# A decoder kernel: top-32 selection from three of each segment's eight, the tie check on GpSimd, activation tables loaded by hand

## The chip, the cores and the metric

The kernel runs on one core of a Trainium2 chip. The metric is the device time of one execution in microseconds (us); lower is better. The engines are named as in the profile: PE (TensorE matmul) and PEld (its weight load), DVE (VectorE), ACT (ScalarE), POOL (GpSimd) and SP (SyncE, which here only issues DMAs). A q behind an engine's name (DVEq) is its sequencer: register and branch instructions.

## The reference

For four batches of 256 tokens with 128 channels the reference computes three layers in a row. The change touches the second and the third.

```
x = LN(x + mamba(x))                                  # layer 1
scores = Q K^T / sqrt(32)                             # layer 2: [4, 4 heads, 256, 1601]
topv, topi = top_k(scores, 32)
attn = scatter(softmax(topv)); c_t = mean_heads(attn) @ V
x = LN(x + LN(film, s4d and feed-forward of (x, c_t)))
logits = x @ router_w.T + router_b                    # layer 3: 8 experts, 2 per token
topk_w, topk_idx = top_k(softmax(logits), 2); topk_w /= sum(topk_w)
out = sum_e w_e * (gelu(x @ w1[e].T + b1[e]) @ w2[e].T + b2[e]); x = LN(x + out)
```

## The kernel before

All instructions and semaphores are written by hand, one program per engine (`block.sync`, `gpsimd`, `scalar`, `tensor`, `vector`), and every engine works through its own queue in order. Layer 1 (0 to about 249 us) is a state-space scan. Then one loop over g does layers 2 and 3: g counts the 32 pairs of a tile t (128 tokens, eight of them, R = 2 per batch) and a head k (four), `t, k = divmod(g, NH)`. In step g each engine does its part of head g and of earlier tiles:

- PE makes the scores of head g + 2 (`scores`, L913) in PSUM, ACT copies them to SBUF (`evacuate`, L665 and L667).
- DVE reads the 1601 scores of a row in 28 segments of 57 (the last of 62) and keeps each segment's eight largest in `cand` (`segment_max`, MAX8, L1357). `largest(g)` then finds the row's 32 largest among those 224: MAX8 gives the first eight (L1370), MATCH_REPLACE8 strikes them out (L1372, its values loaded by a MATCH_VALUE_LOAD of the same line), MAX8 gives the next eight (L1376), four MAX8 and three MATCH_REPLACE8 in all. Behind each of the seven stand some segments of head g + 1 (`next_chunk`), so that DVE has work while a result comes out of its pipeline. When DVE is done with a head it raises `top_found`.
- ACT then counts with one Sign activation how many scores lie below and above the 32nd value (`count`, L678). `ties(t)` (DVE, L1389 and L1390) puts a penalty where the 31st and the 32nd value are equal. POOL adds count and penalty to `flag` (L511), SP moves the 128 x 4 flags to one partition by DMA (L362), and DVE's `checked(t)` reduces and compares them (L1410 to L1414), loads the answer into a register (L1415) and branches: a head with a flagged row is selected again from all 1601 scores (`exact`: ten passes over 1601 columns, eight MAX8 and MATCH_REPLACE8 among them). No instruction of `exact` is in this trace. Behind the branch DVE writes `ngmax` (L1425) and `etop` (L1426).
- The softmax goes over to ACT and back: Exp of `etop` (`exp_top`, L684), sum on DVE (L1383), Ln (`log_sums`, L689), `ebias` on POOL (L515), then Exp over all 1601 columns for each head (`exponents`, L695). DVE masks the result (`masked`, L1433). POOL adds the four heads (L522, L525, L527, 1601 columns each); PE transposes the sum (L981) and multiplies by V (L987), with ACT copying in between (L705, L712).
- The rest of layer 2 and layer 3 of batch b run as `tail(b, i)`, i = -1 to 8, spread over the steps g behind it (`tails_at`). Its experts (PE L1064 and L1075, Gelu on ACT L731, DVE L1531) fall on tiles 4 and 6 and, for the last two batches, behind the last tile. The router's two weights come from the difference of the two largest logits: Exp on ACT (L752), then on DVE 1 + e, the reciprocal and a product (L1507 to L1509), the one-hot rows (L1511, L1512) and their sum `wd` (L1513), for which the experts' sums L1531 wait.

Where k = 0, DVE does `largest(g)` of the new tile first and then `checked(t - 1)`; ACT does `count` of the last head first; POOL does `flag`. Where k = 1, ACT does in this order: `exp_top`, the router's Exp (if tail step 5 falls there), the scores' copy, at times the queries' copies (L602, L604), `log_sums` and two `exponents`.

ScalarE holds one set of functions at a time. In the kernel before, the compiler puts an ACT_TABLE_LOAD ahead of each activation whose function isn't in the set that it takes to be loaded; Copy, Identity, Sign and Abs are in every set. The line of such a load is that of the activation behind it.

## Time and profile before

| | us |
|---|---|
| three runs | 1237.95, 755.28, 757.46 (median 757.46) |
| the profiled execution | 757.84 |
| its span, first to last instruction | 756.0 |
| layer 1 | 0 to about 249 |
| the eight tiles of layer 2, with layer 3 of batches 0 and 1 | 249 to 640 |
| the rest | 640 to 756 |

The span is the trace's own time; what the run takes beyond it (1.84 us) lies around it. A step's own time is read from the trace between the starts of two instructions, and what holds the end is read from the chain of work that ended last. The mean clock that TensorE was granted is 0.829 of 2.4 GHz.

### The profile page before, as it was taken

What the parts mean: (1) busy time and instruction counts of PE and PEld (TensorE: products, weight loads), DVE (VectorE), ACT (ScalarE), POOL (GpSimd) and SP (SyncE); (2) the same over time, 40 slices, a digit from 0 to 9 for tenths busy, and PEclk for the clock granted to TensorE, in tenths of its full rate; (3) what the DMA queues carried; (4) which work ended last, traced back from release to release, by engine and by line L of the source; (5) the groups of instructions that cost most, each with busy time, mean ns of one, the idle gap of its engine ahead of it and who ended that gap; (6) DMA issues with size and microseconds to landing.
All of it is one profiled execution on the core that took longest, in us unless ns stands there. A gap on an engine that the chain in (4) does not pass through costs nothing.

```text
span 756.0 us, 8585 instructions
## 1 busy us (share of the span) xinstructions
PE 516.5 (68%) x2626; PEld 390.2 (52%) x2626; DVE 577.6 (76%) x1917; ACT 419.1 (55%) x692; POOL 151.8 (20%) x159
## 2 busy tenths in 40 slices
PE   2355757467577955674758879867978737695596
PEld 1234536355566522251635657635757636584386
DVE  2997897887879796979879888789898796655322
ACT  1849837246323454657366687476787564940162
POOL 1461025232010000403123013024023024100000
PEclk9658679878869975776795989998989968899689
DMA  8100000000024000000100000100000000000000
GB/s 251 55 0 1 0 0 2 0 1 0 1 94 169 1 0 1 0 2 0 34 0 0 2 1 0 41 1 1 1 0 1 9 0 2 0 1 8 0 1 7
DMA packets 6750, 13.07 MB, mean 17 GB/s; under 512 B 2237, under 2 KB 5418, under 8 KB 6314
## 3 DMA queue, kind: packets, MB, share of 16 engines
q1 hardware_dynamic: 6698, 12.48, 5.3%
q8 instruction: 20, 0.33, 0.2%
q14 instruction: 32, 0.26, 0.1%
HBM read 11.81 MB, written 0.52 MB: 16 GB/s over the span
## 4 chain that ended last, share of the span: by engine, by line
PE 37%; DVE 34%; ACT 16%; issue 9%; POOL 2%; DMA 1%; DVEq 0%; SPq 0%; POOLq 0%; ACTq 0%
PE M L1075 6%; PE TT L1064 6%; PE M L846 6%; DVE big L1433 5%; DVE cand L1357 5%; PE M L987 4%; DVE big L1174 3%; DVE big L1180 3%; DVE big L1167 3%; PE S L913 2%; ACT big L665 2%; DVE cand L1372 2%; PE TT L805 2%; ACT att L695 2%; DVE top L1376 1%
## 5 line engine op out<-in xcount | busy, mean ns | idle before, releaser
L913 PE MATMUL S<-ctxT,QT 97*128 97x512 f32 (+1 forms) x256 | 114.6, 598 | 45.1 <-ACT big L665 33.9
L1357 DVE MAX8 cand<-big 128x8 f32<-128x57 f32 (+1 forms) x896 | 126.7, 203 | 2.1 <-ACT big L665 2.1
L913 PEld LDWEIGHTS S<-ctxT,QT 97*128 97x128 f32 x256 | 54.0, 221 | 107.4 <-issue 62.7
L833 PE MATMUL S<-early,sel 96*128 96x256 bf16 x128 | 24.9, 339 | 76.3 <-DVEq L1182 52.7
L1064 PE MATMUL TT<-x2T,moe_w 128*128 128x256 f32 x256 | 68.9, 417 | 9.8 <-ACT shared L731 9.6
L846 PE MATMUL M<-big,ident 128*128 128x256 f32 x256 | 73.8, 453 | 1.6 <-DVE big L1180 1.6
L1174 DVE TENSOR_TENSOR_SCAN big<-big 128x1024 f32<-128x1024 f32 x32 | 72.5, 2308 | 3.0 <-ACT big L590 0.8
L1075 PE MATMUL M<-moe_w,shared 128*128 128x128 f32 x512 | 65.2, 286 | 10.8 <-DVEq L1534 10.1
L1433 DVE SCALAR_TENSOR_TENSOR big<-big,top,att 128x1601 f32<-128x1601 f32 x32 | 58.9, 1883 | 17.5 <-ACT att L695 15.8
L731 ACT ACTIVATE shared<-TT,cols 128x256 f32<-128x256 f32 x128 | 52.2, 472 | 36.1 <-PE TT L1064 35.6
L1075 PEld LDWEIGHTS M<-moe_w,shared 128*128 128x128 f32 x512 | 63.5, 200 | 14.3 <-issue 11.5
L846 PEld LDWEIGHTS M<-big,ident 128*128 128x128 f32 x256 | 60.4, 240 | 13.8 <-ACT QT L604 2.0
L590 ACT ACTIVATE big<-big,a_neg 128x255 f32<-128x255 f32 x128 | 52.4, 494 | 25.7 <-DVEq L1156 25.7
L678 ACT ACTIVATE early<-big,top 128x1601 bf16<-128x1601 f32 x32 | 52.2, 1632 | 23.7 <-DVEq L1378 22.1
L1064 PEld LDWEIGHTS TT<-x2T,moe_w 128*128 128x128 f32 x256 | 50.5, 209 | 20.4 <-ACT shared L731 12.9
L833 PEld LDWEIGHTS S<-early,sel 96*128 96x128 bf16 x128 | 13.1, 114 | 85.5 <-DVEq L1182 56.2
L695 ACT ACTIVATE att<-big,ebias 128x1601 f32<-128x1601 f32 x32 | 51.0, 1626 | 6.7 <-DVE big L1433 6.6
L665 ACT ACTIVATE big<-S 128x1024 f32<-128x1024 f32 x32 | 32.4, 1014 | 26.3 <-PE S L913 20.5
L393 POOL TENSOR_SCALAR rstd<-mv 128x2 f32<-128x2 f32 x22 | 4.8, 217 | 209.9 <-DVE mv L1116 209.9
L1167 DVE TENSOR_TENSOR big<-big,S 128x1024 f32<-128x1024 f32 x32 | 37.4, 1208 | 6.6 <-PE S L833 5.8
L1531 DVE SCALAR_TENSOR_TENSOR acc<-M,wd,acc 128x128 f32<-128x128 f32 x56 | 17.0, 346 | 30.9 <-PE M L1075 28.5
L1180 DVE TENSOR_TENSOR big<-big,S 128x1024 f32<-128x1024 f32 x32 | 37.2, 1204 | 0.0
(263 smaller groups left out, 956.7 us busy)
## 6 DMA issues: line engine op xcount, KB each, us to landing
moe_w<-in_moe_w SPq DMA_DIRECT2D x2, 2048.0 KB
ctxT<-in_ctxT SPq DMA_DIRECT2D x4, 600.4 KB
wts<-in_wts SPq DMA_DIRECT2D x1, 1444.0 KB, 8.1
dft<-in_dft SPq DMA_DIRECT2D x1, 768.0 KB, 10.6
rows<-in_rows SPq DMA_DIRECT2D x1, 644.5 KB, 10.8
xs_<-in_x SPq DMA_DIRECT2D x1, 512.0 KB, 4.4
V<-in_conv SPq DMA_DIRECT2D x1, 512.0 KB, 9.1
idft<-in_idft SPq DMA_DIRECT2D x1, 512.0 KB, 12.0
```

Of the source, the lines that this page charges most:

```text
L590: ins = A(abar[:, u % 2, c, j, 1:T], dt_[:, b % 2, c, 1:T], ACT.Exp, scale=a_neg[:, c * NS + i:c * NS + i + 1])
L678: A(junk, s[:, t % 2, k, :], ACT.Sign, scale=-1.0, bias=top[:, t % 2, k, TOPK - 1:TOPK], accum_out=counts[:, k:k + 1]).then_inc(counted, 1)
L695: A(prob[:, k % 2, :], s[:, t % 2, k, :], ACT.Exp, bias=ebias[:, k:k + 1]).then_inc(prob_ready, 1)
L846: ins = mm(M[:, c, 0:T], ident[:, :], hst[:, u % 2, c, j, :], start=False, stop=(u == NU - 1 and j == UN - 1))
L913: mm(S[:, 512 * q:512 * q + w], QT[:, k, r * P:(r + 1) * P], ctxT[:, b % 2, 512 * q:512 * q + w], start=True, stop=True).then_inc(s_ps, 1)
L1064: ins = mm(TT[:, f // 2, (f % 2) * T:(f % 2 + 1) * T], moe_w1[:, e, f, :], x2T[:, :], start=True, stop=True)
L1075: ins = mm(M[:, 0, (R * (e % 2) + r) * D:(R * (e % 2) + r + 1) * D], gm[:, e % 2, f, r * P:(r + 1) * P], moe_w2[:, e, f, :], start=(f == 0 ...
L1167: link(TTN(hst[:, u % 2, c, :, :], ux[:, b % 2, c, :].unsqueeze(1).to_broadcast([P, UN, T]), half_b, ALU.mult), c == CH - 1)
L1174: nc.vector.tensor_tensor_scan(hf, abar[:, u % 2, c, :, :].rearrange("p n t -> p (n t)"), hf, 0.0, ALU.mult, ALU.add).then_inc(scan_done, 1)
L1180: TTN(hst[:, u % 2, c, :, :], hst[:, u % 2, c, :, :], half_c, ALU.mult).then_inc(hc_ready, 1)
L1357: link(nc.vector.max(cand[:, g % 2, q, :], s[:, t % 2, k, q * SEG:end]), q == NSEG - 1)
L1433: STT(out=sk, in0=sk, scalar=top[:, t % 2, k, TOPK - 1:TOPK], in1=prob[:, k % 2, :], op0=ALU.is_ge, op1=ALU.mult).then_inc(masked_ready, 1)
```

## The change

1. **Selection over three of eight.** `largest` works on `near`, the three largest of each of the 28 segments (84 columns, read from `cand` with a step), in place of all 224. Three MAX8 and three MATCH_REPLACE8 on it give 24 values and strike them out. The last eight come from two lists of eight: the largest of what is left of `near`, and the largest of `far` (the fourth to eighth of each segment, 140 columns). One MAX8 each, and a third over these 16. There are eight holes for segments in place of seven.
2. **The check on GpSimd.** The tie penalty is worked out on POOL, with a second condition (the 24th value must be above the 32nd); then POOL compares the flags and reduces them over the 128 partitions, once to one number (`anyi`) and once to four (`headi`). DVE's `ties`, the DMA and DVE's five small instructions go; DVE only waits, loads the register and branches.
3. **Tables by hand.** `table(name)` puts a load where the set changes. Exp and Ln of the softmax both use one set that has both functions; Gelu and Tanh share another.
4. **The router's weights.** Tanh of minus half the difference takes the place of Exp (it stands ahead of `exp_top` now), and DVE makes both weights with one TENSOR_SCALAR each.

```diff
+EXP, EXP_LN = "exp_and_others", "natural_log_exp_and_others"
+SILU_SIN, GELU = "silu_and_others", "gelu_and_others"
...
+NEAR = 3
...
-        cand2 = sb("cand2", [P, NSEG * 8])
+        cand2 = sb("cand2", [P, NSEG, NEAR])
+        last = sb("last", [P, 16])
...
-                if k == 0 and 1 <= t <= B * R:
-
-                    sp.wait_ge(flags_ready, t)
-                    sp.dma_start(flagrow[:, :].rearrange("o (p k) -> o p k", k=NH), flag[:, :]).then_inc(flags_moved, 16)
...
-                    pool.wait_ge(ties_ready, t)
+                    pool.wait_ge(top_found, NH * t)
+                    tt = top[:, (t - 1) % 2]
+                    pool.tensor_tensor(tie[:, :], tt[:, :, TOPK - 2], tt[:, :, TOPK - 1], ALU.subtract)
+                    link(pool.tensor_tensor(tie2[:, :], tt[:, :, TOPK - 9], tt[:, :, TOPK - 1], ALU.subtract))
+                    link(pool.tensor_tensor(tie[:, :], tie[:, :], tie2[:, :], ALU.mult))
+                    link(pool.tensor_scalar(tie[:, :], tie[:, :], 0.0, -4.0 * G, ALU.is_le, ALU.mult))
                     pool.wait_ge(counted, NH * t)
                     if t >= 2:
-                        pool.wait_ge(flags_moved, 16 * (t - 1))
+                        pool.wait_ge(heads_ready, 2 * (t - 1))
                     pool.tensor_tensor(flag[:, :], counts[:, :], tie[:, :], ALU.add).then_inc(flags_ready, 1)
+                    pool.wait_ge(flags_ready, t)
+                    link(pool.tensor_scalar(flag[:, :], flag[:, :], COUNTED - 0.5, None, ALU.is_lt))
+                    pool.tensor_reduce(anyi[:, :], flag[:, :], mybir.AxisListType.XYZWC, ALU.max).then_inc(heads_ready, 1)
+                    pool.tensor_reduce(headi[:, :], flag[:, :], mybir.AxisListType.C, ALU.max).then_inc(heads_ready, 1)
...
+            def table(name):
+
+                if loaded[0] != name:
+                    nc.scalar.preload_act_table_set(name)
+                loaded[0] = name
...
             def exp_top(t):
 
+                table(EXP_LN)
                 act.wait_ge(top_ready, t + 1)
...
             def log_sums(t):
 
+                table(EXP_LN)
                 act.wait_ge(ssum_ready, t + 1)
...
             def exponents(t, k):
+                table(EXP_LN)
...
+                for b, i in tails_at(g):
+                    if i == 5:
+
+                        table(GELU)
+                        act.wait_ge(wexp_in, b + 1)
+                        A(wtop[:, :, 1], wtop[:, :, 0], ACT.Tanh, scale=-0.5).then_inc(wexp_out, 1)
                 if k == 1 and 1 <= t <= B * R:
                     exp_top(t - 1)
-                for b, i in tails_at(g):
-                    if i == 5:
-
-                        act.wait_ge(wexp_in, b + 1)
-                        A(wtop[:, :, 1], wtop[:, :, 0], ACT.Exp).then_inc(wexp_out, 1)
...
-                src = flat(cand[:, g % 2])
-                link(nc.vector.max(tk[:, 0:8], src), True, next_chunk)
-                for j in range(1, 4):
-                    link(nc.vector.match_replace(cand2[:, :], tk[:, 8 * j - 8:8 * j], src, LOWEST), True, next_chunk)
...
+                near, far = cand[:, g % 2, :, 0:NEAR], cand[:, g % 2, :, NEAR:8]
+                link(nc.vector.max(tk[:, 0:8], near), True, next_chunk)
+                link(nc.vector.match_replace(cand2[:, :, :], tk[:, 0:8], near, LOWEST), True, next_chunk)
...
+                link(nc.vector.max(last[:, 8:16], far), False)
+                link(nc.vector.max(last[:, 0:8], cand2[:, :, :]), True, next_chunk)
+                link(nc.vector.max(tk[:, 24:32], last[:, :]), True, next_chunk)
...
-                dve.wait_ge(flags_moved, 16 * (t + 1))
-                link(nc.vector.tensor_reduce(headf[:, :], flagrow[:, :].rearrange("o (p k) -> o k p", k=NH), AX, ALU.min))
-                link(TS(headf[:, :], headf[:, :], COUNTED - 0.5, None, ALU.is_lt))
-                link(nc.vector.tensor_copy(headi[:, :], headf[:, :]), False)
-                link(nc.vector.tensor_reduce(anyf[:, :], headf[:, :], AX, ALU.add))
-                link(nc.vector.tensor_copy(anyi[:, :], anyf[:, :]))
-                found = dve.value_load(anyi[0:1, 0:1], min_val=0, max_val=NH)
+                dve.wait_ge(heads_ready, 2 * (t + 1))
+                found = dve.value_load(anyi[0:1, 0:1], min_val=0, max_val=1)
...
-                    link(TS(wtop[:, :, 2], wtop[:, :, 1], 1.0, None, ALU.add))
-                    link(nc.vector.reciprocal(wtop[:, :, 2], wtop[:, :, 2]))
-                    link(TTN(wtop[:, :, 3], wtop[:, :, 1], wtop[:, :, 2], ALU.mult))
+                    link(TS(wtop[:, :, 2], wtop[:, :, 1], 0.5, 0.5, ALU.mult, ALU.add), False)
+                    link(TS(wtop[:, :, 3], wtop[:, :, 1], -0.5, 0.5, ALU.mult, ALU.add))
```

The first place is ACT's queue where the softmax of tile 0 begins. Before (etop is the 32 values less the row's maximum, QT the queries, lnsum the logarithm of the sum, att the exponentials):

```order
L684 ACTIVATE etop<-etop 128x128
L665 ACTIVATE big<-S 128x1024
L667 ACTIVATE big<-S 128x577
L602 ACTIVATE x1T<-M 128x256
L604 ACTIVATE QT<-M 96x1024
L689 ACT_TABLE_LOAD
L689 ACTIVATE lnsum<-ssum 128x4
L695 ACT_TABLE_LOAD
L695 ACTIVATE att<-big,ebias 128x1601 x4
```

The same place now:

```order
L550 ACT_TABLE_LOAD
L706 ACTIVATE etop<-etop 128x128
L686 ACTIVATE big<-S 128x1024
L688 ACTIVATE big<-S 128x577
L619 ACTIVATE x1T<-M 128x256
L621 ACTIVATE QT<-M 96x1024
L712 ACTIVATE lnsum<-ssum 128x4
L719 ACTIVATE att<-big,ebias 128x1601 x4
```

The two loads around lnsum are gone; one stands ahead of etop, and its instruction is issued before the wait for DVE. In the whole program ACT has 48 loads before and 31 now, 13 of them in layer 1 in both.

The second place is DVE's queue at the check of a tile, behind the last head's selection of the first step of the next tile. Before (headf and headi are the four heads' flags, anyi their sum):

```order
L1376 MAX top<-cand 128x8
L1357 MAX cand<-big 128x8 x4
L1410 TENSOR_REDUCE headf<-flagrow 1x4
L1411 TENSOR_SCALAR headf<-headf 1x4
L1412 CAST headi<-headf 1x4
L1413 TENSOR_REDUCE anyf<-headf 1x1
L1414 CAST anyi<-anyf 1x1
L1415 TENSOR_LOAD anyi
```

The same place now, from the last MATCH_REPLACE8 of the head on:

```order
L1401 MATCH_REPLACE cand<-top,cand 128x84
L1381 MAX cand<-big 128x8 x3
L1402 MAX last<-cand 128x8
L1403 MAX last<-cand 128x8
L1381 MAX cand<-big 128x8 x3
L1404 MAX top<-last 128x8
L1381 MAX cand<-big 128x8 x3
L1431 TENSOR_LOAD anyi
```

Five instructions between the selection and the register's load are gone, and three MAX8 end the selection where one did.

The third place is POOL's queue from the flags of tile 0 to the softmax's bias. Before, flag and ebias stand alone between a normalisation's rstd and the rest (the penalty of the next batch's mask, and the sum of the heads):

```order
L393 TENSOR_SCALAR rstd<-mv 128x2
L394 TENSOR_TENSOR rstd<-rstd,half 128x2
L511 TENSOR_TENSOR flag<-counts,tie 128x4
L515 TENSOR_TENSOR ebias<-ngmax,lnsum 128x4
L497 TENSOR_SCALAR ctxT<-gmask8 1x1601
L522 TENSOR_TENSOR avg<-big 128x1601
```

Now:

```order
L507 TENSOR_TENSOR tie<-top 128x4
L508 TENSOR_TENSOR tie2<-top 128x4
L509 TENSOR_TENSOR tie<-tie,tie2 128x4
L510 TENSOR_SCALAR tie<-tie 128x4
L514 TENSOR_TENSOR flag<-counts,tie 128x4
L516 TENSOR_SCALAR flag<-flag 128x4
L517 TENSOR_REDUCE anyi<-flag 1x1
L518 TENSOR_REDUCE headi<-flag 1x4
L522 TENSOR_TENSOR ebias<-ngmax,lnsum 128x4
```

Seven instructions are added there for each tile, and DVE's register load waits for the eighth row.

## Rows read from the trace of the kernel before

**Rows 1.** The page: its span.

```profile
span 756.0 us, 8585 instructions
```

**Rows 2.** Stretches: length, then busy time (instructions) of PE, PEld, DVE, ACT, POOL, PEclk.

```profile
249.00:300.00 51.00, 35.41 (x106) 18.61 (x104) 43.43 (x280) 25.10 (x34) 1.62 (x5) 0.79 0.00 1
...
442.00:500.00 58.00, 47.27 (x268) 37.62 (x267) 46.80 (x215) 38.68 (x59) 12.11 (x10) 0.94 0.06 14
```

**Rows 3.** Chain of waits: shares by line in 249 to 640 us; one MAX8 on it.

```profile
by line: DVE cand L1357 10.1%; DVE big L1433 9.4%; issue 7.9%; PE M L987 6.5%; PE M L1075 5.7%; PE TT L1064 5.1%; PE S L913 4.2%; ACT big L665 3.8%; DVE cand L1372 3.4%; DVE top L1376 2.8%; ACT att L695 2.5%; ACT big L667 2.3%; PE M L966 2.
...
274.64 0.29 DVE top L1376
```

**Rows 4.** Groups on DVE, shapes apart: count, busy us, mean ns, idle ahead.

```profile
L1357 DVE MAX8 cand<-big 128x8 f32<-128x57 f32 x864 | 122.7, 203 | 2.1 <-ACT big L665 2.1
...
L1376 DVE MAX8 top<-cand 128x8 f32<-128x224 f32 x96 | 36.2, 378 | 0.1
L1372 DVE MATCH_REPLACE8 cand<-top,cand 128x224 f32<-128x224 f32 x96 | 36.1, 376 | 0.0
...
L1389 DVE TENSOR_TENSOR tie<-top 128x4 f32<-128x4 f32 x8 | 7.1, 891 | 1.4 <-DVE cand L1357 1.2
...
L1498 DVE MAX8 lmax<-lg 128x8 f32<-128x8 f32 x8 | 0.9, 160 | 0.1
```

**Rows 5.** Timeline, tile 0's check and softmax: start, us, what.

```profile
287.60 1.05 DVE L1410 TENSOR_REDUCE headf<-flagrow 1x4 f32<-1x512 f32 x1 [0.17 <-DVE cand L1357]
...
290.45 0.17 DVE L1425 TENSOR_SCALAR ngmax<-top 128x4 f32<-128x4 f32 x1 [1.18 <-issue]
...
296.89 1.02 ACT L604 ACTIVATE QT<-M 96x1024 f32<-96x1024 f32 x1 [3.82 <-PE M L899]
...
299.44 1.28 ACT L695 ACT_TABLE_LOAD   x1
...
300.74 3.15 ACT L695 ACTIVATE att<-big,ebias 128x1601 f32<-128x1601 f32 x2
```

**Rows 6.** Groups on ACT: the table loads ahead of Ln.

```profile
L689 ACT ACT_TABLE_LOAD x8 | 10.3, 1283 | 0.1
```

**Rows 7.** Who waited for whom: us in total, times, the longest.

```profile
DVE big L1433 <- ACT att L695: 15.8, 5, 5.4
...
ACT etop L684 <- DVEq L1427: 6.3, 1, 6.3
```

**Rows 8.** Timeline, tile 2's softmax.

```profile
384.32 2.05 PE L1007 MATMUL TT<-n,dft 128*128 128x128 f32 x16 [1.11 <-ACT QT L604]
...
388.87 0.42 DVE L1472 TENSOR_TENSOR mixed<-mixed 128x256 f32<-128x256 f32 x1
...
389.80 3.68 DVE L1433 SCALAR_TENSOR_TENSOR big<-big,top,att 128x1601 f32<-128x1601 f32 x2 [0.50 <-DVE mixed L1472]
```

**Rows 9.** Timeline, the router's weights of batch 0.

```profile
441.18 3.02 POOL L522 TENSOR_TENSOR avg<-big 128x1601 f32<-128x1601 f32 x1 [6.47 <-DVE big L1433]
...
441.42 2.80 DVE L1509 TENSOR_TENSOR wtop<-wtop 128x2 f32<-128x2 f32 x1
...
445.16 0.18 DVE L1513 TENSOR_TENSOR wd<-oh 128x16 f32<-128x16 f32 x1
```

**Rows 10.** Timeline, the check of tile 3.

```profile
419.74 0.20 POOL L511 TENSOR_TENSOR flag<-counts,tie 128x4 f32<-128x4 f32 x1
...
425.12 1.05 DVE L1410 TENSOR_REDUCE headf<-flagrow 1x4 f32<-1x512 f32 x1 [0.17 <-DVE cand L1357]
```

**Rows 11.** Groups on POOL: the longest, and one of the shortest.

```profile
L522 POOL TENSOR_TENSOR avg<-big 128x1601 f32<-128x1601 f32 x8 | 24.1, 3018 | 50.0 <-DVE big L1433 38.7 <-issue 11.3
...
L411 POOL MEMSET phase<- 128x1 f32 x1 | 0.1, 98 | 0.1
```

**Rows 12.** Timeline, PE's product of the mean weights and V: tiles 1 and 3.

```profile
326.95 5.91 PE L987 MATMUL M<-att,V 128*128 128x128 f32 x26 [0.63 <-ACT att L705]
...
419.93 3.17 PE L987 MATMUL M<-att,V 128*128 128x128 f32 x26 [0.69 <-ACT att L705]
```

42 lines of the change are left out of this document (21 added, 21 removed).

## The prediction

> **What bounds the kernel now.** I read the page first, for the span of the profiled execution: 756.0 us [rows 1], its own time being 757.84. Then the stretches, tile by tile. In the first tile of layer 2 (249 to 300 us) DVE is busy 43.4 of 51 us; where the experts run (442 to 500) PE is busy 47.3 of 58 and DVE 46.8 [rows 2]. So DVE is the fullest engine at first and shares that place with PE later. Busy time doesn't say what holds the end, so the chain of waits comes next [rows 3]. In the 391 us from 249 to 640 it gives DVE's segments 10.1%, the mask 9.4%, PE's L987, L1075 and L1064 17% together, and the two instructions that the change shortens only 3.4% (L1372) and 2.8% (L1376). What is to be seen is that the end is set by DVE, ACT and PE in turn. Work taken off one of them counts only where the chain runs through it. Then come the groups, for the price of one instruction, and the timeline at the joints.
>
> **1. Selection.** A MAX8 takes 203 ns on 57 columns and 378 ns on 224, so 175 / 167 = 1.05 ns a column; MATCH_REPLACE8 takes 376 ns on 224 and is priced alike [rows 4]. Three MAX8 and three MATCH_REPLACE8 lose 140 columns each, and the fourth MAX8 too: 7 x 0.147 = 1.03 us a head. On the queue a MAX8 of 378 ns holds up the next by 0.29 us [rows 3], 0.08 less than its length. So what is added is the MAX8 over 140 columns at 0.29 - 0.08 = 0.21, and the one over 16 at about 0.17 - 0.08 = 0.09, by the 160 ns of one over 8 columns [rows 4]. Net 0.73 us a head, 23 us of DVE over 32 heads. No row shows a MAX8 that reads with a step. If the step doubled the time of a column, near's 84 would cost what 168 do, and the gain would be 7 x 56 x 1.05 = 0.41, less 0.15 for far and 0.30 for the added ones: nothing. That is the lower end. I take 0.73, by the nearest row that reads with a step: ngmax (four columns, one in 128 bytes) takes 0.17 us [rows 5], no more than MAX8's 0.16 over eight that lie together [rows 4]. On the path: L1376 holds 2.8% of 391 = 10.9 us of the chain at 0.29 each, 37 instructions, three a head: 12 heads. 12 x 0.73 = **8.8 us**. The eighth hole hides the added links, as the seven do now.
>
> **2. The check on DVE.** From the first reduction at 287.60 to ngmax at 290.45 pass 2.85 us [rows 5]. The register's load and the branch stay (about 1.15, the idle 1.18 ahead of ngmax); 1.7 go. The two instructions of `ties` are of ngmax's size, 0.17 each where nothing is in their way (L1389's mean of 891 ns [rows 4] must have blocked ones in it), with their gaps 0.5 us. That makes 2.2 us a tile, 18 over eight. But ACT waited for etop once, 6.3 us in the first tile [rows 7]; in the others it is still with copies or Gelus when etop is ready. So **2.2 us** on the path, the rest becomes idle time on DVE.
>
> **3. The check on POOL.** It now has four instructions for the tie, one comparison and two reductions over the partitions. The first five are 128x4, as flag is, at 0.2 us and 0.1 for the link: 1.5 us. The first tile's tie part runs while ACT counts. The tightest place with a head between is tile 3, where flag runs at 419.74 behind a normalisation and DVE reads at 425.12 [rows 10]. DVE will come 0.7 earlier, at 424.25 with the 0.17 of its wait gone; POOL needs 419.74 + 1.2 (tie) + 0.3 (flag) + 0.3 (comparison) = 421.5 and then the two reductions. So they may take 2.7 us together before DVE waits. No row shows a reduction over partitions on POOL. Bounds: not below a POOL instruction with nothing to do, 0.1 us [rows 11]; above, if it went through the 128 partitions one by one at that price, 12.8 us each. I take 0.7 to 1.5 us each, nearest to the small instructions on the same 128x4 tile: the four columns are 1/400 of what L522 reads in 3.02 us. Then DVE waits nowhere by more than 0.3 us: **0 us**. Behind the waiting register load stand ngmax, etop and the next head's selection, so what DVE waits there is lost to all of them, until the slack that terms 1 and 2 leave on DVE is used up. For a reduction the Trainium skill gives a price (GPSIMD Engine Reference, Cross-partition): 247,699 ns at [128, 2048]; as an estimate by columns that is 0.5 us for four. No run shows that it scales so.
>
> **4. The tables.** A load takes 1.283 us, eight times the same [rows 6]. Between the end of QT (297.91) and the exponentials (300.74) ACT does two loads and an Ln of 0.2 [rows 5]; without the loads they start 2.57 us earlier. The new load ahead of etop is issued before ACT waits for DVE, so it is hidden. ACT has 17 loads fewer after layer 1, 22 us. Which count? DVE waited for the exponentials five times, 15.8 us in all, 5.4 at the longest [rows 7]: in tiles 0, 1, 3, 5 and 7. In tiles 2, 4 and 6 other DVE work ends last: in tile 2 PE's L1007 starts when QT is there, DVE must do six products behind it, and the mask starts at 389.80, behind the last of them at 388.87 [rows 8]. There the earlier exponentials just wait. 5 x 2.57 = **12.8 us**. The cover that would fail if DVE were much later is small: DVE comes 0.7 to 1.4 us earlier by term 1.
>
> The first rule I weigh here. The trace shows no more than 1.28 us from QT's end to Ln's start for a switch. The Trainium skill (ScalarE: Activation LUTs, What ACT_TABLE_LOAD costs) counts 1.38 us of drain beside the load, 2.66 in all; by it the ten loads of this term would give 26.6 us in place of 12.8. The row decides: I keep 12.8 and give the other no chance.
>
> **5. The router's weights.** L1509, a product of 128x2, takes 2.80 us from 441.42 on and ends as POOL's L522 does (441.18 + 3.02 = 444.20); `wd` follows at 445.16 [rows 9]. A DVE product with two SBUF inputs waited for POOL's sum. Now there is no product before `wd` itself, so the four one-hot rows run inside the block and `wd` is what is blocked, until 444.20: 0.96 us earlier, in three of four batches (in the last POOL is idle and 0.2 is saved, off the path). **2.9 us.**
> A second rule, which speaks against this: the Trainium skill (SBUF — State Buffer, Who interferes with whom) lets tensor_scalar take the shared port pair too, in a mode of two ports. Then the new TENSOR_SCALARs would be blocked as the product is, and the three places would give 0.6 instead of 2.9. No row here has one beside a long POOL instruction.
>
> **The sum.** 8.8 + 2.2 + 0 + 12.8 + 2.9 = 26.7 us off the present chain. No path can get shorter by more than what is taken from it, at an equal PE clock, and others lie close behind: of the five waits for the exponentials the four beside the longest share 10.4 us [rows 7], so some are near or below the 2.57 of the loads and are covered only if DVE comes earlier too. I take 3 us off for that: 23.7. 757.84 - 23.7 = 734.1; the profiled execution lies 0.38 above the median of the runs (757.46), so **733.7 us**.
>
> **The rivals.**
> *The chain moves to PE (15%).* PE's work is untouched, and in the expert tiles PE is as full as DVE [rows 2]. If of term 1 only the first tile's five heads count (3.7 us), of term 4 only the first tile and two others (7.7), and term 5 not, 3.7 + 2.2 + 7.7 - 1 = 12.6 are left: 745. Against it: the chain's own rows place 12 heads on it.
> *More than that (14%).* PE runs its 26 matmuls of L987 in 5.91 us in tile 1 and 3.17 in tile 3 [rows 12], near the ratio of its two clock levels, 1.2 and 2.4 GHz, and the granted clock is 0.79 in the sparse first tile and 0.94 in the dense one [rows 2]. If less waiting between its work brings the high clock to tiles 1 and 2, each L987 there gives 2.7 us and the scores some: 8 us more, 726.
> *Slower: the reductions go through the partitions one by one (7%).* 12.8 us each, 25.6 together. DVE waits 25.6 - 2.7 = 23 us in each of eight tiles; about 3 of them fall into slack, since terms 1 and 2 free 4 x 0.73 + 2.2 = 5.1 a tile and the path gets less than half. 8 x 20 = 160: 757.5 - 24 + 160 = 894. The point from which it decides: the gain is gone when DVE waits 6 us a tile, the two reductions then taking 9 together, and the kernel is 2% slower from 11 on. For it: nothing in the trace shows POOL crossing partitions, and before, a DMA did it. Against it: four columns are little data.
> *The same, but milder (10%).* 4 us each: a wait of 5.3, 2.3 beyond the slack, 18 us: 752.
> *The selection falls back (2%).* It doesn't give the right 32 where eight or more of a row's 32 are fourth or lower in their segments; the check then runs `exact`, ten passes of about 1.8 us. From the reference's inputs I count no such row among the 4096; one would cost 18 us: 752.
>
> **How the numbers follow.** My forecast has 52%. Its own range is 727 to 741: term 1 between 3 and 9, term 4 between 8 and 14, term 5 between 0.6 and 3, the joints between 1 and 5. With the rivals, 722 to 750 leaves out the slow reductions, the milder ones and the fallback: 19%. Two per cent (15.1 us, below 742.3) is about what a measurement of this kernel can tell from no change. Faster: 52 + 14 and, of the moved chain, 9 = 75%. Same: 6 + 10 + 2 = 18%. Slower: 7%.
>
> **What would show it.** In the profile after: 31 loads on ACT, none between QT and Ln; MAX8 of 84 columns near 231 ns, of 140 near 290, MATCH_REPLACE8 near 229 (above 300 the step costs); two POOL reductions of at most 1.5 us and no idle time of DVE ahead of ngmax beyond 1.3; the exponentials of tile 0 some 8 us earlier; `wd` at the end of POOL's L522; DVE's idle time in the tiles up by 15 us or more. The forecast is wrong if a reduction takes over 3 us, if the path gains nothing in tiles 1, 3, 5 and 7, or if PE's clock differs by more than 0.03.

## The result and the profile after

The changed kernel takes 719.14 us (median; 718.05 to 728.84) and the kernel before 757.67 on the same chip: a ratio of 0.950, 95% interval 0.947 to 0.954. That is 38.5 us, where 24 were forecast; 719 lies under the predicted range, which began at 722. The profiled execution took 719.63. Of the runs, the kernel before's 1237.95 and the changed kernel's 728.84 were in a slow state, and the ratio leaves them out.

The span [rows 1], and the two stretches that answer to [rows 2] (same columns):

```profile
span 717.7 us, 8619 instructions
```

```profile
246.00:288.00 42.00, 30.44 (x100) 16.49 (x98) 37.17 (x285) 23.54 (x33) 3.28 (x12) 0.88 0.00 1
413.00:470.00 57.00, 47.93 (x274) 38.06 (x273) 42.02 (x215) 36.70 (x57) 14.62 (x17) 0.97 0.01 3
```

The stretches are cut to each kernel's own first tile: from the first MAX8 of layer 2 to tile 0's first mask it took 51.8 us and takes 43.5. DVE has 6 us less to do there, and the granted clock of PE is 0.88 instead of 0.79. The first expert tile, from tile 3's mask to tile 4's, went only from 62.3 to 60.7 us, though DVE has 5 us less to do in that stretch: there, DVE wasn't the bound.

The chain of waits over 246 to 606 us, which answers to [rows 3]:

```profile
by line: issue 15.0%; DVE cand L1381 11.3%; DVE big L1449 9.2%; PE M L1102 6.0%; PE TT L1091 4.9%; PE M L1014 4.4%; PE S L940 3.1%; ACT big L686 2.5%; ACT early L699 2.4%; ACT shared L757 2.1%; PE TT L1050 2.1%; ACT big L688 1.8%; DVE oh L1
```

DVE's segments and mask lead as before. Of `largest`, which had 3.4% and 2.8% in two lines, no line is among the first twelve; the 26 products went from 6.5% (L987) to 4.4% (L1014); and a line that the prediction didn't have on the path has come up, `oh` L1526.

The groups, as in [rows 4], [rows 6] and [rows 11]. These are the prices that the prediction could only bound:

```profile
L550 ACT ACT_TABLE_LOAD x31 | 39.8, 1283 | 1.3 <-PEq L1658 0.7
...
L1526 DVE TENSOR_SCALAR oh<-iota,lidf,wtop 128x8 f32<-128x8 f32 x8 | 10.2, 1280 | 0.1
L1402 DVE MAX8 last<-cand 128x8 f32<-128x140 f32 x32 | 9.3, 291 | 0.0
...
L1398 DVE MAX8 top<-cand 128x8 f32<-128x84 f32 x32 | 7.4, 233 | 0.0
...
L1401 DVE MATCH_REPLACE8 cand<-top,cand 128x84 f32<-128x84 f32 x32 | 7.4, 230 | 0.0
...
L1404 DVE MAX8 top<-last 128x8 f32<-128x16 f32 x32 | 5.1, 160 | 0.0
...
L518 POOL CROSS_LANE_REDUCE headi<-flag 128x4 int32<-128x4 f32 x8 | 3.2, 395 | 0.0
L517 POOL CROSS_LANE_REDUCE anyi<-flag 128x1 int32<-128x4 f32 x8 | 2.6, 325 | 0.6
```

A MAX8 that reads three of every eight values takes 231 to 246 ns for 84 of them: the step costs nothing. A reduction over the 128 partitions takes 0.33 to 0.40 us, which settles the slow rivals. (The prediction's estimate of 0.5, scaled to four columns from the figure for [128, 2048] in the Trainium skill, GPSIMD Engine Reference, Cross-partition, was a little high.) One group is not what was forecast: L1526, a TENSOR_SCALAR over 8 columns, has a mean of 1280 ns where its neighbour L1527 takes 280.

Tile 0's softmax, as in [rows 5]:

```profile
277.24 1.28 ACT L550 ACT_TABLE_LOAD   x1
280.75 0.31 ACT L706 ACTIVATE etop<-etop 128x128 f32<-128x128 f32 x1 [2.23 <-DVEq L1443]
...
286.37 1.02 ACT L621 ACTIVATE QT<-M 96x1024 f32<-96x1024 f32 x1 [3.58 <-PE M L926]
287.29 0.19 ACT L712 ACTIVATE lnsum<-ssum 128x4 f32<-128x4 f32 x1
287.79 3.15 ACT L719 ACTIVATE att<-big,ebias 128x1601 f32<-128x1601 f32 x2 [0.31 <-POOL ebias L522]
```

The load stands ahead of ACT's wait for DVE, Ln follows QT without one, and the exponentials start at 287.79 instead of 300.74: 13.0 us earlier, of which 4.7 are layer 1's. The waits, as in [rows 7]: DVE waited for the exponentials five times and 15.8 us, now three times:

```profile
DVE big L1449 <- ACT att L719: 7.4, 3, 3.5
```

PE multiplies the mean weights by V once a tile, with 26 products [rows 12]. In the kernel before three of the eight such groups ran long, and they are among the five longest pieces of the chain of waits from 249 to 640 us:

```profile
326.95 5.93 PE M L987 x26
365.98 5.30 PE M L987 x26
527.25 4.81 PE M L987 x26
```

The first of them, tile 0's mean, now:

```profile
312.85 3.17 PE L1014 MATMUL M<-att,V 128*128 128x128 f32 x26 [0.69 <-ACT att L729]
```

All eight now take 3.17 us.

**Where the time went.** The landmark of each tile is the start of its first mask (L1433, now L1449). In the two traces it comes earlier by 12.9 us in tile 0, then 19.3, 24.1, 28.3, 29.9, 34.3, 36.4 and 38.3 in tile 7, and the end by 38.3. The first MAX8 of layer 2 (L1357, now L1381) starts at 245.96 instead of 250.61: 4.7 us are gained ahead of all that the prediction counted. The other 33.6 lie in layer 2, most of them in its first four tiles.

The gain in layer 1 has a cause that can be seen in the order of ACT's work. First batch 3 in the kernel before, then in the changed one:

```profile
177.31 0.56 ACT L573 ACTIVATE shared<-TT,cols 128x256 f32<-128x256 f32 x1
177.88 1.28 ACT L574 ACT_TABLE_LOAD   x1
179.18 0.63 ACT L574 ACTIVATE shared<-shared 128x512 f32<-128x512 f32 x1
```

```profile
169.29 1.28 ACT L550 ACT_TABLE_LOAD   x1
173.31 0.56 ACT L588 ACTIVATE shared<-TT,cols 128x256 f32<-128x256 f32 x1 [2.73 <-PE TT L843]
```

The compiler loads the table in front of the Exp that needs it, behind the wait for PE. `table(EXP)` in `softplus` stands ahead of that wait, and the load is over 2.73 us before PE is ready. Layer 1 has as many loads as before; their place is what differs.

### The profile page after: what moved, and what is told of

It reads as the page before. It is cut to its first block, busy times and chain, and to the rows that moved or that the text cites. A ratio compares the mean times of both kernels' runs of the same rounds, so it can differ in the third digit from the quotient of the medians.

```text
span 717.7 us, 8619 instructions
## 1 busy us (share of the span) xinstructions
PE 499.8 (70%) x2626; PEld 377.2 (53%) x2626; DVE 533.6 (74%) x1921; ACT 396.8 (55%) x675; POOL 166.0 (23%) x215
## 4 chain that ended last, share of the span: by engine, by line
PE 35%; DVE 34%; issue 12%; ACT 12%; POOL 4%; DMA 1%; SPq 0%; DVEq 0%; POOLq 0%; ACTq 0%
PE M L1102 7%; PE M L873 6%; DVE cand L1381 6%; PE TT L1091 5%; DVE big L1449 5%; DVE big L1201 3%; DVE big L1207 3%; DVE big L1194 3%; PE M L1014 3%; PE S L940 2%; PE TT L832 2%; PE TT L1050 2%; ACT shared L757 1%; DMA V<-in_conv 1%; ACT big L686 1%
## 5 line engine op out<-in xcount | busy, mean ns | idle before, releaser
L1381 DVE MAX8 cand<-big 128x8 f32<-128x57 f32 (+1 forms) x896 | 129.0, 203 | 2.1 <-ACT big L686 2.1
L860 PE MATMUL S<-early,sel 96*128 96x256 bf16 x128 | 24.1, 330 | 74.0 <-DVEq L1209 51.8
L873 PE MATMUL M<-big,ident 128*128 128x256 f32 x256 | 70.8, 439 | 3.1 <-DVE big L1207 3.1
L757 ACT ACTIVATE shared<-TT,cols 128x256 f32<-128x256 f32 x128 | 52.1, 472 | 37.4 <-PE TT L1091 34.3
L1102 PEld LDWEIGHTS M<-moe_w,shared 128*128 128x128 f32 x512 | 64.5, 203 | 12.6 <-issue 10.1
L1091 PE MATMUL TT<-x2T,moe_w 128*128 128x256 f32 x256 | 66.1, 404 | 5.2 <-ACT shared L757 4.9
L1449 DVE SCALAR_TENSOR_TENSOR big<-big,top,att 128x1601 f32<-128x1601 f32 x32 | 58.9, 1883 | 9.1 <-ACT att L719 7.4
L873 PEld LDWEIGHTS M<-big,ident 128*128 128x128 f32 x256 | 57.8, 230 | 14.3 <-issue 3.5
L719 ACT ACTIVATE att<-big,ebias 128x1601 f32<-128x1601 f32 x32 | 51.0, 1626 | 14.5 <-DVE big L1449 11.9
L1091 PEld LDWEIGHTS TT<-x2T,moe_w 128*128 128x128 f32 x256 | 48.6, 202 | 15.0 <-ACT shared L757 8.2
L860 PEld LDWEIGHTS S<-early,sel 96*128 96x128 bf16 x128 | 12.8, 111 | 82.9 <-DVEq L1209 55.4
L1194 DVE TENSOR_TENSOR big<-big,S 128x1024 f32<-128x1024 f32 x32 | 37.4, 1208 | 5.5 <-PE S L860 4.7
## 6 DMA issues: line engine op xcount, KB each, us to landing
rows<-in_rows SPq DMA_DIRECT2D x1, 644.5 KB, 11.4
V<-in_conv SPq DMA_DIRECT2D x1, 512.0 KB, 10.1
```

The lines of the kernel that those rows point to most:

```text
L719: A(prob[:, k % 2, :], s[:, t % 2, k, :], ACT.Exp, bias=ebias[:, k:k + 1]).then_inc(prob_ready, 1)
L757: A(gm[:, e % 2, f, :], TT[:, f // 2, (f % 2) * T:(f % 2 + 1) * T], ACT.Gelu, bias=col("moe_b1", FT * e + f)).then_inc(eg_ready, 1)
L873: ins = mm(M[:, c, 0:T], ident[:, :], hst[:, u % 2, c, j, :], start=False, stop=(u == NU - 1 and j == UN - 1))
L1091: ins = mm(TT[:, f // 2, (f % 2) * T:(f % 2 + 1) * T], moe_w1[:, e, f, :], x2T[:, :], start=True, stop=True)
L1102: ins = mm(M[:, 0, (R * (e % 2) + r) * D:(R * (e % 2) + r + 1) * D], gm[:, e % 2, f, r * P:(r + 1) * P], moe_w2[:, e, f, :], start=(f == 0 ...
L1194: link(TTN(hst[:, u % 2, c, :, :], ux[:, b % 2, c, :].unsqueeze(1).to_broadcast([P, UN, T]), half_b, ALU.mult), c == CH - 1)
```

## How the runs are read

One execution of each run was profiled, and three figures are taken from its trace. Layer 1 is the time from ACT's first Identity of layer 1 (at 14.7 us before, 15.6 after; it hangs on the first transfers) to the first MAX8 of layer 2. Layer 2 is the time from there to the end of the last instruction. The third is the busy time of PE in layer 2, always 1782 matmuls (fillers apart), which is short where the granted clock is high.

| kernel | median us | layer 1 | layer 2 | PE busy in it |
|---|---|---|---|---|
| before | 757.67 | 236.0 | 503.08 | 366.71 |
| before, second profile | 757.53 (one run) | 235.7 | 503.06 | 366.71 |
| b_fill | 755.28 | 236.2 | 503.14 | 384.24 with fillers |
| b_l1 | 754.06 | 230.9 | 505.83 | 372.51 |
| b_sel | 747.82 | 234.6 | 493.30 | 364.93 |
| b_tab | 743.51 | 232.4 | 495.01 | 369.65 |
| b_chk | 748.80 | 235.5 | 496.25 | 365.04 |
| b_tabsel | 727.51 | 229.9 | 477.71 | 360.69 |
| a_lnload | 738.71 | 230.9 | 488.17 | 360.09 |
| a_selold | 737.49 | 230.5 | 484.67 | 365.01 |
| a_fill | 733.35 | 230.1 | 485.20 | 381.31 with fillers |
| a_hold_eo | 730.70 | 236.8 | 481.99 | 358.71 |
| a_l1late | 727.65 | 233.2 | 475.58 | 366.50 |
| a_hold_wd | 722.40 | 229.9 | 474.96 | 359.84 |
| a_recip | 721.76 | 232.0 | 471.12 | 353.86 |
| a_fill4 | 717.84 | 229.9 | 469.48 | 362.00 with fillers |
| after | 719.14 | 230.3 | 469.48 | 354.83 |
| after, second profile | 718.98 | 228.7 | 469.49 | 354.87 |

(The kernel before had medians of 754.9 to 756.3 beside the runs other than the first.)

## Experiments: the parts one by one

**The selection alone (b_sel)** on the kernel before.

```diff
-                holes = [7]
+                holes = [8]
-                src = flat(cand[:, g % 2])
-                link(nc.vector.max(tk[:, 0:8], src), True, next_chunk)
+                near, far = cand[:, g % 2, :, 0:NEAR], cand[:, g % 2, :, NEAR:8]
+                link(nc.vector.max(tk[:, 0:8], near), True, next_chunk)
```

> The kernel before with the new selection alone (three of each segment's eight, the far columns read once). Theory A (the chain passes through DVE, ACT and PE in turn; the gain of the whole change is layer 1's loads 4.7, the tables, about 9 of the selection, and a higher PE clock in tiles 0 to 2): this part alone gives 8.8 us and perhaps 2 of the clock, 757.5 - 9 to 11 = 746.5 to 748.5. Theory B (DVE bounds layer 2 nearly everywhere, and what it saves counts by its length): 23 us of DVE over 32 heads give 15 or more, below 742.

Measured: 747.82 against 754.94, ratio 0.989 (0.983 to 0.996). Layer 2 is 9.8 us shorter, and DVE is busy 23.0 us less in it (375.92 to 352.90): theory A's range, and not a gain by DVE's whole saving.

**The tables and the tanh weights alone (b_tab)**: ACT's program and the two weights on DVE are those of the changed kernel.

```diff
+                table(EXP_LN)
                 act.wait_ge(top_ready, t + 1)
                 A(etop[:, :, :], etop[:, :, :], ACT.Exp).then_inc(etop_ready, 1)
```

> The kernel before with the hand-loaded activation sets and the tanh weights alone (old selection, old check). Theory A: layer 1 4.7 us earlier, as in the whole change, the five exponentials up to 12.8, the router's weights 1; with DVE no earlier some of the five are not covered: 14 to 18 us in all, 739.5 to 743.5, and the loads ahead of etop and Ln gone. Theory B (DVE bounds): 4.7 for layer 1, 2.6 in the first tile, little else: 749 to 750.

Measured: 743.51, ratio 0.983 (0.975 to 0.990), 11.4 us in all where theory A had 14 to 18. Layer 1 is 3.5 shorter, layer 2 8.1. DVE's waits for the exponentials at the masks fell from 15.8 to 5.2 us.

**The check on GpSimd alone (b_chk).**

```diff
-                    sp.dma_start(flagrow[:, :].rearrange("o (p k) -> o p k", k=NH), flag[:, :]).then_inc(flags_moved, 16)
+                    pool.tensor_reduce(anyi[:, :], flag[:, :], mybir.AxisListType.XYZWC, ALU.max).then_inc(heads_ready, 1)
```

> The kernel before with the tie check wholly on GpSimd alone (old selection, automatic loads, old router weights). Theory A: 2.2 us, in the first tile, 755.3 (754 to 757). Theory B (DVE bounds): 2.2 us a tile of DVE's work in eight tiles, 10 or more, below 747.5.

Measured: 748.80, ratio 0.992 (0.989 to 0.994); layer 2 is 6.8 us shorter. Both theories miss: the first tile gives 2.0, as forecast, but the stretch to tile 2's mask gives 3.0 more. There the 26 products of L987 took 3.17 us where they took 5.29 in the kernel before, 2.1 of the 3.0 us, and no instruction of the check accounts for them.

Together the three singles make 24.7 us by their medians, where the whole makes 38.5, or 36.8 on the chip of its second timing. What happens when they are joined?

**Selection and tables together (b_tabsel).**

> The kernel before with the selection, the tables and the tanh weights, without the check on GpSimd. The parts alone gave 7.1, 11.4 and 6.1 us of 754.9, 24.6 in all, where the whole change gives 37. If the parts only add up: 755 - 18.5 = 736.5. Theory A (they help each other, by the clock and because DVE's earlier operands let the shorter ACT chain count): 24 or more, 731 or less, and the check then brings more than its 6 on top.

Measured: 727.51 against 755.82, ratio 0.966 (0.959 to 0.973): 28.3 us, where the two alone gave 18.5. The check then adds another 8.5. So joined they give more than the sum of the single ones. In layer 2 it is 25.4 us where the two alone gave 17.9, and PE is busy 6.0 us less there, where the two alone had 1.2 more between them: part of the surplus is likely PE's clock, and how much isn't shown.

**The other way round: one part undone in the changed kernel.** a_selold takes `largest` and `cand2` back to 224 columns.

> The changed kernel with the old selection over 224 columns (seven holes); the rest stays. Theory A now says: layer 2 (from the first selection to the end) is 27.5 us shorter at an equal busy time of TensorE, of which the selection about 9, and 6 more came from TensorE's clock, which any edit may lose. So 719 + 8 to 15 = 727 to 734. Rival (the selection is hidden where the other parts already shortened the chain): 722 to 725.

Measured: 737.49 against 756.31, ratio 0.977 (0.970 to 0.984), above the expected range. Its four runs fall into two pairs, near 733 us at a clock of 0.834 and 0.837 and near 742 at 0.825; the profile is of one of the first, and its layer 2 is 15.2 us longer.

a_lnload puts the two loads around Ln back:

```diff
-                table(EXP_LN)
                 act.wait_ge(ssum_ready, t + 1)
+                table(LN)
                 A(lnsum[:, :], ssum[:, :], ACT.Ln, scale=float(NH)).then_inc(lnsum_ready, 1)
+                table(EXP_LN)
```

> The changed kernel with the Ln in a set of its own again: two loads more a tile, behind the wait for ssum and between Ln and the exponentials, as in the kernel before; all else as changed. By the prediction's term 4 it gives back 5 x 2.57 = 12.8 us in layer 2. Read at an equal busy time of TensorE (0.5 us of length for one of its busy time, by the two pairs with equal code), b_tab alone gave 9.6 of the tables and the weights together: so I expect 8 to 13 at equal clock, 727 to 733. Rival (the exponentials are not waited for in most tiles): 2.6 to 5, 722 to 724.

Measured: 738.71 against 755.88, ratio 0.980 (0.975 to 0.984): layer 2 is 18.7 us longer, more than expected. By the masks seven of the eight tiles pay 1.8 us or more, but not all of it is for the loads. DVE waits for the exponentials at the masks of tiles 0, 1, 3, 5 and 7, the same five as in the kernel before, 11.2 us more than in the changed kernel (18.6 less 7.4):

```profile
DVE big L1451 <- ACT att L721: 18.6, 5, 5.9
```

In tiles 2 and 4 the mask starts right behind DVE's products, as in the changed kernel, so the exponentials aren't what it waits for. Of the 1.8 us of tile 2, 1.4 are lost before QT, behind PE's scores and its turning of the mean, which ran at the low clock. First the changed kernel at that place, then a_lnload:

```profile
339.00:345.00 6.00, 4.41 (x21) 2.60 (x20) 5.13 (x35) 4.90 (x8) 4.76 (x11) 0.87 0.00 0
```

```profile
343.00:350.00 7.00, 6.81 (x20) 4.02 (x18) 6.13 (x43) 4.84 (x7) 5.03 (x11) 0.50 0.00 0
```

Another 2.5 us lie behind tile 7's mask, where none of the sixteen added loads stands and PE is busy 2.0 us longer. By the waits the loads are worth 11.2 us here and 10.6 in b_tab: about the same, with the other parts or without them.

a_recip takes the router's weights back to Exp, reciprocal and product:

```diff
-                        table(GELU)
+                        table(EXP_LN)
                         act.wait_ge(wexp_in, b + 1)
-                        A(wtop[:, :, 1], wtop[:, :, 0], ACT.Tanh, scale=-0.5).then_inc(wexp_out, 1)
+                        A(wtop[:, :, 1], wtop[:, :, 0], ACT.Exp).then_inc(wexp_out, 1)
```

> The changed kernel with the router's weights by Exp, addition, reciprocal and product (Exp in the set that the next Exp needs anyway, so no load more). L1526's block falls on the product again and wd stays at the end of GpSimd's addition: 0.3 us a place. a_hold_wd showed that 2.7 us earlier at each place are not on the path at all. So layer 2 within 1 us at equal clock, 718 to 721; with other clock phases up to 726. Rival (the prediction's term 5): 2.9 us more at an equal clock.

Measured: 721.76, ratio 0.955 (0.951 to 0.960). Layer 2 is 1.6 us longer, but only 0.4 of it up to tile 7's mask, where the three places of term 5 lie. The other 1.2 come behind it, where the expectation overlooked something: its Exp stands between Gelus there, and the trace has 33 loads in place of 31.

```profile
686.91 1.28 ACT L550 ACT_TABLE_LOAD   x1
688.21 0.21 ACT L777 ACTIVATE wtop<-wtop 128x2 f32<-128x2 f32 x1
688.43 1.28 ACT L550 ACT_TABLE_LOAD   x1
```

The likely cause of the 1.2 us is these two loads, and not the arithmetic on DVE; no run tells the two apart.

## Experiments: layer 1

**One load moved back (a_l1late).**

```diff
-                table(EXP)
                 act.wait_ge(ssm_ps, 2 * b + 1)
...
                     link(A(sp_p[:, c, :], TT[:, 0, T:2 * T], ACT.Relu, scale=col("w_dt", c), bias=col("b_dt", c)))
+                table(EXP)
```

> The changed kernel with one load moved back: in softplus the load of exp_and_others stands behind the Relu, behind the wait for PE, where the compiler had put it before. Theory A: layer 1 gets the 4.7 us back that it gained, since four loads of 1.28 stand on the path again: 719.1 + 4.7 = 723.8 (723 to 725). Rival: layer 1's end was earlier by the transfers at the start or by the clock, and the load's place is nothing: 719 to 720.

**Only layer 1's loads moved (b_l1)**: the kernel before with all loads by hand, layer 2's where the compiler has them.

```diff
+                table(EXP)
                 act.wait_ge(ssm_ps, 2 * b + 1)
...
                 act.wait_ge(ssum_ready, t + 1)
+                table(LN)
                 A(lnsum[:, :], ssum[:, :], ACT.Ln, scale=float(NH)).then_inc(lnsum_ready, 1)
```

> The kernel before with loads by hand: in layer 1 placed as in the changed kernel (ahead of the waits), in layer 2 where the compiler has them (48 loads in all, behind the waits, Ln in a set of its own). Theory A: the first selection 3 to 7 us earlier, at 244 to 247.5 us, layer 2 as in the kernel before at 503 give or take 3 for the clock; 749 to 752 of the 755 to 757. Rival (the earlier end of layer 1 is the clock's or the transfers' doing): first selection at 249 to 251, 755 to 757.

Measured: a_l1late 727.65 against 754.94, ratio 0.964 (0.958 to 0.970); its layer 1 is 233.2 us, 2.9 more than the changed kernel's. b_l1: 754.06 against 756.31, ratio 0.997 (0.993 to 1.000), not told from no change by the times; its layer 1 is 230.9, 5.1 less than before. Five traces with the compiler's places have 234.6 to 236.2 (mean 235.6). Eleven with the new places have 228.7 to 232.4 (mean 230.5). A twelfth, a_hold_eo below, has 236.8 with the same code for layer 1 and a longer low stretch of PE's clock there, so layer 1 also swings by itself. The places bring about 5 us, some 3 of them by `softplus` alone. How much of that is the hidden load and how much PE's clock isn't separated: for the same 845 matmuls of layer 1 PE was busy 149.17 us in the kernel before, 145.13 in b_l1, 147.10 in a_l1late and 144.30 in the changed kernel, and a_hold_eo, which has the places and none of the gain, had 148.70.

Both runs showed something that neither was made for. b_l1 gained 5.1 us in layer 1 and gave 2.7 back in layer 2, whose instructions it shares with the kernel before. a_l1late lost 2.9 in layer 1 and 6.1 more in layer 2, whose instructions are the changed kernel's. Layer 2 of the four (columns as in [rows 2]), in the order before, b_l1, after, a_l1late:

```profile
250.61:753.69 503.08, 366.71 (x1782) 272.19 (x1780) 375.92 (x1688) 293.53 (x432) 93.83 (x83) 0.85 0.02 4
```

```profile
245.01:750.84 505.83, 372.51 (x1782) 274.68 (x1780) 375.78 (x1688) 293.68 (x432) 93.88 (x83) 0.84 0.02 4
```

```profile
245.96:715.44 469.48, 354.83 (x1782) 262.56 (x1780) 330.65 (x1692) 271.18 (x415) 107.87 (x139) 0.88 0.02 4
```

```profile
247.11:722.69 475.58, 366.50 (x1782) 270.12 (x1780) 330.54 (x1692) 271.95 (x415) 108.03 (x139) 0.85 0.02 4
```

In each pair DVE, ACT and POOL are busy for the same time within 0.8 us, and only PE isn't: 5.8 and 11.7 us more for the same 1782 matmuls, at a granted clock of 0.84 and 0.85 instead of 0.85 and 0.88. The length follows with 2.75 / 5.80 = 0.47 and 6.10 / 11.67 = 0.52: over the whole layer, half a microsecond for each that PE needs longer.

That the two agree is luck. Up to tile 3's mask a_l1late loses 4.9 us for 10.5 of PE, then nothing up to tile 7's, and behind that 1.3 for 1.3. b_l1 is 0.7 us shorter up to tile 7's mask though PE is busy 2.8 longer there, and loses 3.5 for 3.0 behind it. So a microsecond of PE costs between nothing and all of itself, by where it falls. The comparisons at an equal clock below take 0.5 as an estimate of the mean, no more.

## Experiments: the clock

**The same kernels again (after_again, b_again).**

> The changed kernel as it is, on the chip of this call, to read the others against and to see how far its own executions differ. Theory A (part of the whole change's gain is the granted clock of TensorE, 0.856 in its profiled execution against 0.829 to 0.835 in the kernel before and in each part alone): 717 to 724 us, the runs at a higher mean clock the shorter ones. Rival (the parts simply add up and the clock is a by-product that costs nothing): near 719 whatever the clock.

> The kernel before as it is, for a second profile. The changed kernel's layer 2 came out the same in two profiles, 469.5 us and 354.8 us of busy TensorE. If that holds for the kernel before too, layer 2 takes 503.1 us with 366.7 again, whatever layer 1 took. If the clock differs from execution to execution, it lies 3 or more off.

Measured: 718.98 us (717.68 to 724.60) against 755.82, ratio 0.953 (0.948 to 0.958), and 757.53. Their layers 2 are 469.49 and 503.06 us: within 0.02 us of the first profiles, with each tile's mask at the same distance to 0.1. The four runs of after_again had clocks of 0.857, 0.856, 0.850 and 0.843 with spans of 716.2, 714.8, 717.9 and 722.8 us. So a kernel has a usual course of the clock that mostly comes back to the tenth, not one that is drawn anew, and at times takes another: three of the changed kernel's eight runs on record had 0.850 or less. The longer ones also show that the clock's price over the whole kernel can be higher than 0.5 in layer 2 makes it: 6.6 us of span from a clock of 0.857 to one of 0.843. Nothing here forecasts which course an edit leads to.

**Can the low stretches be filled?** (a_fill, b_fill, a_fill4)

```diff
                 if g + AHEAD < TILES:
                     scores(g + AHEAD)
+                if g in (0, 1, 2, 3, 4, 5, 6, 7):
+                    for _ in range(16):
+                        mm(TT[:, 0, 0:P], ident[:, :], ident[:, :], start=True, stop=True)
```

> The changed kernel with 16 matmuls of ident by ident (128x128, nobody reads them) behind the scores of each of the heads g = 0 to 7 on TensorE, where it waits for ACT. Some 2 to 4 us of TensorE a head, inside waits. Theory A (the low clock of the sparse first tiles costs time on the path: scores and the mean's products run at 1.2 GHz): granted clock of 285 to 335 us up from 0.5 to 0.7 to above 0.85, a few us fewer, 2 to 5. Rival (the clock is not on the path in these tiles): no change, or 1 to 5 us more where a filler stands ahead of a score that is waited for.

> The kernel before with the same fillers. Theory A: its L987 of the first two tiles falls from 5.91 and 5.29 to 3.17 us, and the whole is 4 to 8 us faster, near 748 (of the 757.5). Rival: no change or slower by up to 5.

> The changed kernel with only 4 filler matmuls behind the scores of the heads g = 2 to 11, 1 to 2 us each, inside TensorE's waits (in a_fill 16 made TensorE full from 250 to 290 us and delayed QT's scores by 7 us). If a higher clock in the sparse tiles is worth anything, this shows it: 715 to 718. If it only moves the low stretches to other places, as a_fill did from tile 3 on, 718 to 725, with layer 2 longer than 469.5 us.

Measured: a_fill 733.35, ratio 0.970 (0.965 to 0.974), 14 us slower than the changed kernel; b_fill 755.28, ratio 0.999 (0.998 to 1.001), where theory A had 748, and its L987 took 4.80 and 4.79 us in tiles 1 and 2, not 3.17; a_fill4 (4 fillers, g = 2 to 11) 717.84, ratio 0.950 (0.947 to 0.954), as the changed kernel. In a_fill my dose was wrong: sixteen fillers take 3.8 us and make PE full until 290 us. It lost 8 us there, so it says nothing of the clock in tile 0. a_fill4 is the clean one. The changed kernel from 40 to 80, 80 to 120 and 120 to 160 us behind its first selection, then a_fill4:

```profile
285.96:325.96 40.00, 28.53 (x81) 14.62 (x79) 31.56 (x171) 27.61 (x33) 12.89 (x15) 0.74 0.06 16
325.96:365.96 40.00, 29.43 (x132) 19.04 (x132) 31.56 (x187) 23.17 (x32) 13.74 (x15) 0.87 0.05 13
365.96:405.96 40.00, 29.16 (x134) 19.90 (x134) 32.42 (x177) 26.46 (x41) 13.75 (x17) 0.87 0.02 4
```

```profile
284.31:324.31 40.00, 28.73 (x119) 18.04 (x119) 33.87 (x190) 28.01 (x32) 15.18 (x15) 0.84 0.06 16
324.31:364.31 40.00, 33.20 (x155) 22.76 (x155) 31.55 (x168) 22.15 (x32) 11.45 (x15) 0.86 0.07 17
364.31:404.31 40.00, 30.25 (x116) 20.46 (x117) 30.10 (x176) 25.87 (x41) 13.75 (x17) 0.74 0.00 1
```

The fillers raise the clock from 0.74 to 0.84 in the first of these stretches, and by tile 1's mask 2.3 us are gained. Behind tile 2's mask the clock is 0.74 instead of 0.87, and by tile 3's mask the 2.3 us are gone again to the tenth. A high clock is worth time, but it didn't stay raised: in this kernel a low stretch could be moved and not removed. In b_fill the mean clock rose from 0.83 to 0.85 and the time stayed the same. The mean alone doesn't decide; where it is high matters too.

## Experiments: the router's weights

**GpSimd's addition held back (a_hold_wd, a_hold_eo).**

```diff
                     if t >= 2:
                         pool.wait_ge(aT_ps, 4 * (t - 1))
+                    if t >= 4 and t % R == 0:
+                        pool.wait_ge(wd_ready, t // R - 1)
                     pool.tensor_tensor(avg[:, :], su[:, 0, :], su[:, 1, :], ALU.add).then_inc(added, 1)
```

(a_hold_eo waits for `eo_used`, `NE * (t // R - 2) + 2`.)

> The changed kernel with one wait more: at the router's three places GpSimd's long addition (avg<-big, 3.0 us) waits until wd is formed. If the addition is what blocks the TENSOR_SCALAR of L1526 (2.94 us where 0.28 is its length) and that is on the path, wd comes 2.7 us earlier at each: 8 us, 711; if the products behind wd (L1546) are blocked in its place, nothing is gained, 718 to 720. If L1526 is late for another reason, it stays at 2.9 us.

> The same with GpSimd's addition waiting until the first two experts' outputs are added to acc as well (L1546, 1.4 us more). If the addition blocks those too (two SBUF inputs and one from PSUM), this gains 8 us where a_hold_wd does not; if not, both gain 7 to 8 us, near 711. Rival: the sums of GpSimd come 3 to 4 us later at each place and the mean of the tile waits for them: 719 or more.

The changed kernel at the place of [rows 9] (POOL, then DVE and PE):

```profile
412.90 3.02 POOL L529 TENSOR_TENSOR avg<-big 128x1601 f32<-128x1601 f32 x1 [6.05 <-DVE big L1449]
...
413.01 2.94 DVE L1526 TENSOR_SCALAR oh<-iota,lidf,wtop 128x8 f32<-128x8 f32 x1
...
416.57 0.17 DVE L1528 TENSOR_TENSOR wd<-oh 128x16 f32<-128x16 f32 x1
...
418.46 3.19 PE L1102 MATMUL M<-moe_w,shared 128*128 128x128 f32 x16 [3.40 <-DVEq L1549]
```

And a_hold_wd, which runs 2.1 us ahead of it up to there:

```profile
410.97 0.29 DVE L1528 TENSOR_SCALAR oh<-iota,lidf,wtop 128x8 f32<-128x8 f32 x1
...
411.87 0.17 DVE L1530 TENSOR_TENSOR wd<-oh 128x16 f32<-128x16 f32 x1
...
412.27 3.02 POOL L531 TENSOR_TENSOR avg<-big 128x1601 f32<-128x1601 f32 x1 [7.46 <-DVEq L1531]
...
412.19 0.61 DVE L1548 SCALAR_TENSOR_TENSOR acc<-M,wd,x 128x128 f32<-128x128 f32 x2
...
413.76 2.02 PE L1104 MATMUL M<-moe_w,shared 128*128 128x128 f32 x16 [0.75 <-DVEq L1551]
419.10 2.53 PE L1093 MATMUL TT<-x2T,moe_w 128*128 128x256 f32 x8 [3.32 <-ACT shared L759]
```

Measured: 722.40, ratio 0.954 (0.950 to 0.958), and 730.70, ratio 0.964 (0.960 to 0.968). Without the addition beside it the TENSOR_SCALAR takes 0.29 us, so the addition was what blocked it for 2.94. `wd` comes 2.6 us earlier, as expected, the products behind it (one input from SBUF, one from PSUM) aren't blocked, and PE's wait for DVE falls from 3.40 to 0.75. Right behind it, PE waits 3.32 for ACT's Gelu. Over the whole kernel this is the row of PE's waits for Gelu, in the changed kernel and in a_hold_wd:

```profile
PE TT L1091 <- ACT shared L757: 4.9, 3, 3.2
```

```profile
PE TT L1093 <- ACT shared L759: 12.2, 6, 3.3
```

Three waits more, 7.3 us: what DVE no longer holds up, ACT does, and the kernel isn't faster. Layer 2 is even 5.5 us longer: 0.9 and 1.0 in the expert tiles 4 and 6, whose cause stays open, and 2.3 and 2.2 behind tile 4's and tile 7's mask, where PE is busy 2.4 and 3.4 us longer. (Tile 7's own step is 0.9 shorter.) In a_hold_eo it is 12.5 longer; there ACT's copies and once PE wait for GpSimd's later sums, 4 us more than in the changed kernel, as its rival had it.

## Why the prediction was wrong

The prediction added up what layer 2's own instructions give, at an unchanged PE clock, and put layer 1 at nothing. Both of these steps failed. PE is busy 366.71 - 354.83 = 11.9 us less in layer 2; at 0.5 that is 5.9 us of the 33.6, and 27.7 are left. The span's 38.3 us are then

- 4.7 in layer 1, costed at nothing. The prediction counted the 17 loads fewer behind layer 1. That a load can also move ahead of a wait it saw for `etop`, and not for `softplus`. b_l1 and a_l1late show that the places bring the gain, with PE's clock in it.
- About 6 by PE's clock, an estimate. "No path can get shorter by more than what is taken from it, at an equal PE clock": this condition failed. It was the rival "more than that" (14%, 726 us), which named the right stretch, tiles 1 and 2: L987's 5.91 and 5.29 us both became 3.17, and a third of 4.79 in tile 5 as well, 6.5 us of products that stood on the chain. That the clock differs and costs time is shown; the size isn't, with a price between 0 and 1 for each of the 11.9. By the spans of after_again's runs (6.6 us for 0.014) the 0.027 between the two kernels would even be 13 us of the whole, an estimate too.
- About 28 left for the terms themselves, forecast as 26.7 less 3 for the joints. It is the rest of the sum and shares the clock's error.

The terms, each alone on the kernel before and undone in the changed one, from the table at an equal clock (estimates, with the factor of 0.5; where PE's time differs much, they are off by several us):

| term | forecast | alone | undone |
|---|---|---|---|
| selection | 8.8 | 9.8 - 0.9 = 8.9 | 15.2 - 5.1 = 10.1 |
| check | 2.2 | 6.8 - 0.8 = 6.0 | 8.2 - 2.9 = 5.3 |
| tables | 12.8 | 8.1 + 1.5 = 9.6 with the weights | 18.7 - 2.6 = 16.1 |
| weights | 2.9 | as above | 1.6 + 0.5 = 2.1, with two loads |

(The check undone is b_tabsel against the changed kernel.)

1. **Selection**: right in price (DVE is busy 23.0 us less in b_sel, and 32 times 0.73 is 23.4), and near in what of it lies on the path, 8.9 and 10.1 by the estimates.
2. **The check on DVE**: its 2.0 us in the first tile are as forecast; whether anything comes in the later tiles isn't shown. From b_tabsel to the changed kernel they give another 5.6 us, and 5.3 of it in three stretches where PE is busy 5.8 us less; at 0.5 for each some 3 us would be the check's, at 1 nothing.
3. **The check on POOL**: 0 but for one wait, 1.5 us ahead of tile 7's ngmax (2.88 of idle time where the others have 1.3 to 1.5). With 0.33 and 0.40 us the reductions leave nothing of the two rivals that priced them at 12.8 and 4.
4. **Tables**: right, the price of a switch (1.28 us) and the count of five tiles both: 11.2 and 10.6 us of waits at the masks, where 12.8 were forecast. The 9.6 and 16.1 of the table have PE's clock in them.
5. **Router's weights**: the step that failed outright. It had L1509's block fall on `wd`, with four TENSOR_SCALARs running inside POOL's addition. They don't: the first is held for 2.94 us. `wd` stood 4.0 us behind the addition's start and stands 3.7 behind it now: 0.3 us a place in place of 0.96. The rule of the Trainium skill that spoke against this (SBUF — State Buffer, Who interferes with whom) was the right one: by it the prediction had worked out 0.6 for the three places. And in a_hold_wd, where nothing blocks it and GpSimd's addition comes a little later in its place, the earlier `wd` gained nothing.

So the mechanism held for the selection, the tables and the check's first tile. The weights were wrong, and the two sources outside the list were missed. That the terms' sum lies near the 28 us left proves little, since the clock's share isn't known to better than several us. The rival that moved the chain to PE (745) is refuted by the time, and by the tables, which undone cost 11 us of waits in five tiles, where it had 7.7 in three. Of the other signs, 31 loads and tile 0's exponentials 8 us earlier came true. DVE's idle time in layer 2 rose by 11.7 us (127.2 to 138.8), not by 15. The clock moved by 0.027, short of the 0.03 that I had set as the mark of a wrong forecast: a mark on the mean was too coarse.

## What to carry to other kernels

Where automatic loads are replaced by hand, list the wait ahead of every load, in the whole program and not only where the diff has a purpose: a load moved ahead of a wait is hidden, as far as the wait is long enough (2.73 us to spare in the one shown). Before believing a gain or loss of a few us, compare PE's busy time for the same matmuls: here it accounts for some 6 us, by an estimate, in a kernel of 720, and its price changes from stretch to stretch. And price a wait on the path by what is late right behind it, here at one place: 2.65 us less wait for DVE were 3.32 more for ACT.

## What was unexpected of the hardware

- Two executions of one kernel had layer 2 equal to 0.02 us, while the same instructions took 469.48 or 475.58 us (and 503.08 or 505.83) behind a layer 1 with its loads in other places. Its length alone isn't it: the changed kernel's two executions had 230.3 and 228.7 us there. What sets the clock's course wasn't found.
- Filling PE's waits raised the granted clock from 0.74 to 0.84 where the fillers stood, and 80 us later it was 0.74 instead of 0.87.
- A TENSOR_SCALAR of 128x8 (0.28 us) beside a long GpSimd addition took 2.94 us. A SCALAR_TENSOR_TENSOR with an input from PSUM beside the same addition took 0.61 for two. The Trainium skill has both (SBUF — State Buffer, Who interferes with whom); here the trace agrees.
